# Sixteen copies of a table of taps in DRAM: each of four transfers writes a quarter of the table into all copies, in place of the whole table into four of them

## The chip, the cores and the metric

The kernel runs on one core of one Trainium2 chip. The metric is the device time of the program in microseconds (us), as the median of several runs. Inside the profile, times are microseconds from the start of the profiled span. The engines are TensorE (PE for its matmuls, PEld for its weight loads), VectorE (DVE), ScalarE (ACT), GpSimd (POOL) and SyncE (SP), which here only issues transfers. Sixteen DMA engines carry the transfers.

## What is computed

The input x is 4 sequences of 2048 rows of 512 channels, float32: 8192 rows in all. The reference is

```python
x = x + 0.5 * ffn(layernorm(x))            # a 512x512 linear map, given by sparse Fourier weights, and a bias
x = x + attn(layernorm(x))
x = x + 0.5 * ffn(layernorm(x))            # the same map again

def attn(x):
    h = layernorm(x, norm1_w, norm1_b)
    E = exp(-(tau * dt)[:, None] * t[None, :])          # 64 decaying exponentials over 2048 times
    K = mix @ E                                         # 512 channels x 2048 taps
    x = x + causal_convolution(h, K) + D * h            # per channel, along time
    g = layernorm(x, norm2_w, norm2_b)
    return x + fc2(gelu(fc1(g)))                        # 512 -> 2048 -> 512
```

The causal convolution is the part that uses the table of taps: for each channel, the first 128 values of its kernel K (with D added to the first) preceded by 127 zeros.

## The kernel before

The 8192 rows are 64 tiles of 128 rows, or 16 groups of 4 tiles. The program has three stages.

**First stage** (to about 384 us in the profile): the weights are prepared, and then a software pipeline goes over the tiles (`each_tile`). For every tile it computes the first `x + 0.5*ffn`, writes the result x1 to DRAM (`store`, L443 to 445, one 1 MB transfer for a group), normalizes it again to u, and leaves u on the chip as pairs of float16 halves (`pair_up`, L889 on ACT, counted by the semaphore `u_paired`). The input x of a later group comes in by `load` (L447 to 452).

**Second stage** (about 384 to 590 us): the convolution, in 64 blocks of 8 channels (`OBLOCKS`, counted by `o`). For each block, PE computes the states of the 128-row tiles (`states`, L1800), DVE runs a scan over the tiles (L1396), POOL multiplies by the mixing weights (`mix`, L746), ACT and DVE split the states into float16 halves (`state_part`, L959; `low_part`, L1403), and PE computes the output of the block: `inside` (L1809, 24 matmuls whose weights are a Toeplitz matrix of taps) and `between` (L1818). `y_psum` counts finished blocks. The Toeplitz matrices come from DRAM by `load_taps(o)`, L482, two transfers for each block (256 KB and 128 KB). Their 128 partitions are rows of the same table, shifted by one tap from one partition to the next. These transfers read from sixteen copies of the table, `taps_dram`, each partition from the copy `partition // 4` of its half.

**Third stage** (from about 590 us): fc1, gelu, fc2 and the second ffn, group by group, on PE nearly without a pause.

**The copies.** The table `taps_one` is made once, early in the first stage: 64 blocks x 255 taps x 16 values of float16, 522,240 bytes. `copy_taps(i)`, called four times with i from 0 to 3, copies it into the sixteen rows of `taps_dram`.

**The order on SP.** All transfers are issued by SP, in program order, and all are on one queue. Around the change the order is: `store` and `load` of group 12 (the load is the last one of x, for group 15), the four calls of `copy_taps`, then `store` of groups 13, 14 and 15, each behind a wait for its x1 (`x1_ready`). Then:

```python
sp.wait_ge(taps_copied, 16 * 4)      # all four copies have landed
sp.wait_ge(ffn_psum, TILES)
load_taps(1)
sp.wait_ge(u_paired, TILES)          # the taps' buffers 0, 2 and 3 are used by the first stage until here
load_taps(0)
load_taps(2)
load_taps(3)
```

After that the loop over `o` from 4 on waits for `y_psum` and loads the taps of block `o`; stores of y and loads of later weights stand between them.

**Who waits.** `inside(o)` on PE waits for `taps_loaded` of its buffer; before blocks 0 and 2 it also waits for zeros that POOL writes (L739). ACT waits once, ahead of its first `state_part`, until all stores of x1 have landed (`x1_stored`, shown at L959). POOL, ACT and DVE of the second stage are otherwise chained only to PE's `states`.

Of the kernel before, what the change touches and what calls it, by code (L numbers as in the profile page):

```python
# [42 lines left out]
OC = 8  # L43
OBLOCKS = C // OC
# [10 lines left out]
TAPROWS = 2 * P - 1  # L55
COPIES = 16
# [10 lines left out]
def build(nc, x, wr, wi, ffn_bias, fc1t, fc2t, fc1b, fc2b, n1w, n1b, n2w, n2b, dskip, mixt, log_tau, log_dt,  # L67
# [3 lines left out]
    taps_one = nc.dram_tensor("taps_scratch", (OBLOCKS, TAPROWS, 2 * OC), F16, kind="Internal").ap()  # L71
    taps_dram = nc.dram_tensor("taps_copies", (COPIES, OBLOCKS * TAPROWS * 2 * OC), F16, kind="Internal").ap()
# [4 lines left out]
    with ExitStack() as ctx:  # L77
# [114 lines left out]
        at2, at4, size = 2 * REG, 4 * REG, GT * C  # L192
# [200 lines left out]
        def _(sp):  # L393
# [40 lines left out]

            def copy_taps(i):

                some, size = COPIES // 4, OBLOCKS * TAPROWS * 2 * OC
                sp.dma_start(taps_dram[i * some:(i + 1) * some, :],
                             bass.AP(tensor=taps_one.tensor, offset=0, ap=[[0, some], [1, size]]))\
                  .then_inc(taps_copied, 16)  # L440


# [22 lines left out]
            for i in range(4):  # L465
                copy_taps(i)
# [52 lines left out]
            for o in range(4, OBLOCKS):  # L519
# [10 lines left out]
                blk, i = divmod(o - 5, per)  # L530
# [1440 lines left out]
```

## Time and profile before

| | us |
|---|---|
| median of 3 runs | 2061.05 |
| lowest and highest run | 2059.68 and 2068.64 |
| span of the profiled execution | 2059.4 |

The profiled execution's own time is not given apart from its span; the span is from its first to its last instruction, and the median of the runs is 1.65 us above it. The profile page has busy times by engine, the chain of work that ended last (followed back from the last instruction), and the costliest groups of instructions. The trace also answers for a stretch of time: the instructions in order of time, the same chain in order of time, and the share of the sixteen DMA engines that was busy, with the bytes that they moved.

### The profile page before, as it was taken

The page shows a single profiled execution, that of the slowest core. Times are in us where ns is not written, and L with a number is a line of the kernel's source. Part 1 is how long each engine was busy: PE and PEld are TensorE (multiplying, and loading weights), DVE is VectorE, ACT ScalarE, POOL GpSimd, SP SyncE. Part 2 cuts the span into 40 slices and gives each one's busy share as a digit, 9 for nine tenths or more (in the row PEclk, how much of TensorE's full clock was granted, in tenths as well). Part 3 has the DMA queues.
Part 4 walks back from the last instruction along what each step waited for, and adds up shares of the span by engine and source line. Part 5 has one row for each costly group of instructions (what it writes and reads, how often), then busy time and mean ns, then how long its engine had stood idle before and what let it go on. Part 6 is the DMA issues. An engine that isn't in the chain of part 4 may idle for free.

```text
span 2059.4 us, 34609 instructions
## 1 busy us (share of the span) xinstructions
PE 1892.3 (92%) x12416; PEld 1188.8 (58%) x12416; DVE 1379.5 (67%) x2392; ACT 918.5 (45%) x1525; POOL 966.9 (47%) x674
## 2 busy tenths in 40 slices
PE   7888878199847999999999999999999999999999
PEld 6443334077636566575756657576665756656574
DVE  4789999468884666656576665666656566665663
ACT  3577778355644234242533424244332424433250
POOL 0688778254434254343535434254443525444351
PEclk9999999599988999999999999999999999999999
DMA  7153333359993323233231322323133222313321
GB/s 256 62 185 123 122 123 154 145 147 307 260 340 77 62 57 78 56 76 86 63 66 53 78 67 73 77 62 68 51 78 78 81 59 62 72 54 70 77 42 42
DMA packets 282957, 210.63 MB, mean 102 GB/s; under 512 B 193059, under 2 KB 227491, under 8 KB 280996
## 3 DMA queue, kind: packets, MB, share of 16 engines
q1 hardware_dynamic: 282788, 208.35, 37.0%
q8 instruction: 111, 1.82, 0.4%
q14 instruction: 58, 0.47, 0.1%
HBM read 103.97 MB, written 66.56 MB: 83 GB/s over the span
## 4 chain that ended last, share of the span: by engine, by line
PE 77%; DVE 9%; issue 4%; SPq 3%; DMA 3%; ACT 2%; POOL 2%; another core or an unknown queue 0%; DVEq 0%; ACTq 0%; POOLq 0%
PE psum L1895 32%; PE psum L1851 29%; PE psum L1758 9%; PE psum L1809 3%; SPq L445 2%; DVE bn L1189 2%; PE psum L1721 1%; PE psum L1800 1%; DVE arena L1346 1%; PE psum L1818 1%; DVE ring L1396 1%; DVE va L1182 1%; DMA taps<-taps_copies 1%; POOL arena L663 1%; DVE taps L1318 1%
## 5 line engine op out<-in xcount | busy, mean ns | idle before, releaser
L1895 PE MATMUL psum<-arena 128*128 128x512 f16 x3072 | 668.3, 379 | 0.0
L1851 PE MATMUL psum<-arena 128*128 128x256 f16 x5376 | 598.1, 273 | 40.2 <-DMA arena<-taps 33.6
L1851 PEld LDWEIGHTS psum<-arena 128*128 128x128 f16 x5376 | 525.1, 98 | 116.5 <-issue 42.4
L1895 PEld LDWEIGHTS psum<-arena 128*128 128x128 f16 x3072 | 300.6, 98 | 355.6
L1758 PE MATMUL psum<-m_parts,taps 128*128 128x512 f16 x1536 | 358.6, 390 | 46.4 <-DVE taps L1318 43.3
L778 POOL TENSOR_SCALAR arena<-ring,sc 128x512 f16<-128x512 f32 x192 | 297.9, 1563 | 152.8 <-ACT ring L1032 147.7
L1758 PEld LDWEIGHTS psum<-m_parts,taps 128*128 128x128 f16 x1536 | 151.0, 100 | 227.2 <-issue 67.3
L643 POOL TENSOR_TENSOR va<-va,mhalf 128x4 f32<-128x4 f32 x47 | 48.2, 1025 | 470.8 <-DVE va L1182 470.3
L1046 ACT ACTIVATE ring<-psum 128x256 f32<-128x256 f32 x96 | 36.8, 383 | 355.1 <-PE psum L1851 344.7
L1616 DVE SCALAR_TENSOR_TENSOR arena<-ring,sc,arena 128x512 f16<-128x512 f32 x192 | 177.7, 925 | 11.8 <-POOL arena L778 11.8
L778 POOL TENSOR_SCALAR arena<-spare,sc 128x512 f16<-128x512 f32 x64 | 99.2, 1562 | 182.5 <-ACT spare L1032 180.5
L1032 ACT ACTIVATE ring<-ring,b1p,sc 128x256 f32<-128x256 f32 x192 | 135.1, 704 | 52.9 <-DVE ring L1611 43.6
L746 POOL TENSOR_TENSOR ring<-ring,spare 128x512 f32<-128x512 f32 x64 | 88.9, 1390 | 117.7 <-DVE ring L1396 117.7
L1000 ACT ACTIVATE arena<-arena,va 128x512 f32<-128x512 f32 x64 | 50.3, 810 | 201.7 <-DVE arena L1504 201.7
L1567 DVE SCALAR_TENSOR_TENSOR arena<-psum,sc,arena 128x512 f32<-128x512 f32 x64 | 47.7, 745 | 134.1 <-PE psum L1895 134.0
L1809 PEld LDWEIGHTS psum<-arena,taps 128*128 128x128 f16 x1536 | 106.2, 169 | 46.0 <-issue 25.4
L1809 PE MATMUL psum<-arena,taps 128*128 128x64 f16 x1536 | 105.1, 227 | 29.6 <-DMA taps<-taps_copies 29.6
L1560 DVE SCALAR_TENSOR_TENSOR arena<-psum,sc,arena 128x512 f32<-128x512 f32 x64 | 48.1, 751 | 115.1 <-PE psum L1758 115.0
L965 ACT ACTIVATE arena<-psum,sc 128x512 f32 (+1 forms) x64 | 77.7, 1215 | 70.2 <-PE psum L1818 70.2
L762 POOL TENSOR_TENSOR arena<-arena,b1s 128x512 f32<-128x512 f32 x64 | 100.9, 1606 | 15.4 <-DVE arena L1504 15.4
L1611 DVE TENSOR_TENSOR ring<-psum,ring 128x256 f32<-128x256 f32 x96 | 40.7, 424 | 77.8 <-PE psum L1851 77.7
L1396 DVE TENSOR_TENSOR_SCAN ring<-spare,psum 128x512 f32<-128x512 f32 x64 | 77.6, 1214 | 20.3 <-PE psum L1800 19.9
(192 smaller groups left out, 2457.0 us busy)
## 6 DMA issues: line engine op xcount, KB each, us to landing
arena<-in_x SPq DMA_DIRECT2D x16, 1024.0 KB, 7.3
x_scratch<-arena SPq DMA_DIRECT2D x16, 1024.0 KB, 5.3
taps<-taps_copies SPq DMA_DIRECT2D x64, 256.0 KB, 4.2
y_scratch<-arena SPq DMA_DIRECT2D x32, 512.0 KB, 6.1
arena<-y_scratch SPq DMA_DIRECT2D x15, 1024.0 KB, 6.0
arena<-x_scratch SPq DMA_DIRECT2D x15, 1024.0 KB, 5.5
out<-arena SPq DMA_DIRECT2D x15, 1024.0 KB, 4.4
taps<-taps_copies SPq DMA_DIRECT2D x64, 128.0 KB, 4.9
```

The source lines that it names most:

```text
L746: pool.tensor_tensor(ring[:, i, :].rearrange("p (c t) -> p c t", c=OC), ring[:, i, :].rearrange("p (c t) -> p c t", c=OC), mix_s[:, bass.d ...
L762: pool.tensor_tensor(rbuf[par][:, j, :], rbuf[par][:, j, :], fc2_bias, ALU.add)\
L778: pool.tensor_scalar(hid[:, 0, p if lower else HP + p, :], h32[p % 3][:, 0 if lower else 1, :], scale(S_H), None, ALU.mult).then_inc(h_hig ...
L965: act.activation(stage[:, bass.ds((o - blk * (BLK // OC)) * OC, OC), :], bank(4 + i).rearrange("p (c t) -> p c t", c=OC), ACT.Copy, scale= ...
L1000: act.activation(ybuf[:, j, :], ybuf[:, j, :], ACT.Identity, scale=va[:, 1, j:j + 1], bias=va[:, 2, j:j + 1]).then_inc(z2_ready, 1)
L1032: act.activation(h32[p % 3][:, 0 if lower else 1, at], src, ACT.Gelu, scale=scale(C_W1), bias=b1p[:, p:p + 1] if lower else b1p[:, HP + p: ...
L1396: dve.tensor_tensor_scan(ring[:, i, :], carry[:, :], bank(i), 0.0, ALU.mult, ALU.add)\
L1616: dve.scalar_tensor_tensor(out=hid[:, 1, hc, :], in0=h32[p % 3][:, 0 if lower else 1, :], scalar=scale(S_H), in1=hid[:, 0, hc, :], op0=ALU ...
L1758: last = pe.matmul(dst, act_parts[:, a, k, :], m_parts[:, b, k, :], start=(n == 0), stop=(n == 3 * KC - 1 and not bias))
L1809: pe.matmul(bank(4 + i)[:, c * TILES:(c + 1) * TILES], taps[:, i, :, a, c], u_part(o, b, c, TILES), start=(c == 0 and n == 0), stop=False, ...
L1851: last = pe.matmul(chain(p), w1_sb[i][:, a, k, p * P:(p + 1) * P], gt[:, 4 * i + 2 * b + k, :], start=start and n == 0, stop=stop and n == ...
L1895: last = pe.matmul(bank(4 + j % 2), hid[:, a, hc, j * P:(j + 1) * P], w2_sb[:, b, hc, :], start=(p == 0 and not lower and n == 0), stop=(p ...
```

## The change

`copy_taps` alone changes. Before, call i copied the whole table (one source row, read four times with a step of zero) into rows 4i to 4i+3 of the copies. Now, call i copies the i-th quarter of the table (130,560 bytes, read sixteen times with a step of zero) into the same quarter of all sixteen rows. The number of transfers, the bytes of each, the semaphore and the place in SP's order stay.

```diff
             def copy_taps(i):
 
-                some, size = COPIES // 4, OBLOCKS * TAPROWS * 2 * OC
-                sp.dma_start(taps_dram[i * some:(i + 1) * some, :],
-                             bass.AP(tensor=taps_one.tensor, offset=0, ap=[[0, some], [1, size]]))\
+                size = OBLOCKS * TAPROWS * 2 * OC
+                piece = size // 4
+                sp.dma_start(taps_dram[:, i * piece:(i + 1) * piece],
+                             bass.AP(tensor=taps_one.tensor, offset=i * piece, ap=[[0, COPIES], [1, piece]]))\
                   .then_inc(taps_copied, 16)
```

## Rows read from the trace of the kernel before

**Rows 1.** The page: span, busy time by engine, and the chain that ended last.

```profile
span 2059.4 us, 34609 instructions
...
PE 1892.3 (92%) x12416; PEld 1188.8 (58%) x12416; DVE 1379.5 (67%) x2392; ACT 918.5 (45%) x1525; POOL 966.9 (47%) x674
...
PE 77%; DVE 9%; issue 4%; SPq 3%; DMA 3%; ACT 2%; POOL 2%; another core or an unknown queue 0%; DVEq 0%; ACTq 0%; POOLq 0%
```

**Rows 2.** That chain in order of time, 355 to 420 us: start, us, what.

```profile
364.16 33.21 SPq L445
...
397.44 3.98 another core or an unknown queue
...
401.44 0.62 SPq L482
...
403.06 0.91 SPq L482
...
404.01 7.76 DMA taps<-taps_copies
...
411.91 1.68 PE psum L1809 x24
```

**Rows 3.** Stretches by time: start:end, us, granted PE clock, DMA share, GB/s.

```profile
317.00:322.00 5.00, 1.00 0.98 289
...
364.00:397.00 33.00, 0.59 0.25 109
...
400.00:412.00 12.00, 0.50 0.71 222
...
463.00:618.00 155.00, 0.92 1.02 302
```

**Rows 4.** SP's transfers in order of time, 295 to 420 us: start, us, line, operation.

```profile
316.92 0.38 SPq L452 DMA_DIRECT2D arena<-in_x  x1
317.35 3.19 SPq L438 DMA_DIRECT2D taps_copies<-taps_scratch  x4
```

**Rows 5.** Issues of transfers, whole span: count, size of each, median us to landing.

```profile
x_scratch<-arena SPq DMA_DIRECT2D x16, 1024.0 KB, 5.3
...
taps<-taps_copies SPq DMA_DIRECT2D x64, 128.0 KB, 4.9
taps_copies<-taps_scratch SPq DMA_DIRECT2D x4, 2040.0 KB
```

**Rows 6.** The four stores of x1 (L445) issued between 300 and 420 us.

```profile
DMA to landing us min/median/max: 5.2/50.6/70.4
```

**Rows 7.** All engines in order of time around the second stage's start: start, us, engine, line.

```profile
382.77 1.07 ACT L889 ACTIVATE arena<-taps 128x512 f32<-128x512 f32 x1 [0.79 <-DVE taps L1325]
382.88 1.80 POOL L739 MEMSET taps<- 64x2048 f16 x1 [2.02 <-DVE taps L1325]
383.90 4.42 PE L1800 MATMUL psum<-arena,to_state 128*128 128x512 f16 x12 [22.34 <-ACT arena L889]
...
385.39 3.61 DVE L1396 TENSOR_TENSOR_SCAN ring<-spare,psum 128x512 f32<-128x512 f32 x3 [1.16 <-PE psum L1800]
386.83 1.04 POOL L746 TENSOR_TENSOR ring<-ring,spare 128x512 f32<-128x512 f32 x1 [2.14 <-DVE ring L1396]
...
409.20 1.09 ACT L959 ACTIVATE spare<-ring 128x480 f16<-128x480 f32 x2 [25.36 <-DMA x_scratch<-arena]
409.84 0.66 DVE L1403 TENSOR_TENSOR spare<-ring,spare 64x480 f16<-64x480 f32 x1 [20.83 <-ACT spare L959]
```

**Rows 8.** The 128 loads of taps (L482), whole span.

```profile
DMA to landing us min/median/max: 3.1/4.6/8.9
```

**Rows 9.** DVE in order of time: the first look at group 15's x.

```profile
331.54 1.27 DVE L1189 BATCH_NORM_STATS2 bn<-arena 128x6 f32<-128x512 f32 x2
```

**Rows 10.** Last two loads of x (L452).

```profile
DMA to landing us min/median/max: 7.2/7.5/7.9
```

**Rows 11.** DMA queues from 322 to 345 us: packets, MB, share of 16 engines.

```profile
q8 instruction: 1, 0.02, 0.3%
q14 instruction: 2, 0.02, 0.2%
```

## The prediction

> **What bounds the kernel now.** I read the page first. PE is busy for 92% of the span, and the chain that ended last runs 77% through PE [rows 1]; the change touches no PE work, so it can only act where that chain leaves PE. SP's queue and DMA together have 6% of the chain, so I followed the chain in order of time across the only place where copied taps are first needed, the border between the first two stages. What it shows there [rows 2]: SP spends 33.21 us, from 364.16 on, in issuing one store of x1 (L445). Then 3.98 us pass until the wait for the copies ends, SP issues the first loads of taps, the load of block 0 lands 7.76 us after its issue, and PE begins `inside(0)` at 411.91.
>
> The question is why the store took 33 us to issue, when such stores land 5.3 us after their issue at the median [rows 5]. I looked at the DMA engines by stretches. From 364 to 397 exactly 0.25 of the sixteen were busy, moving 109 GB/s [rows 3], and nothing but the copies was being moved. So four engines work and twelve idle, each of the four at 109/4 = 27.2 GB/s. Each of the four transfers has four destination rows in the code. If different transfers used different engines, more than four would be busy; so each transfer gives one row to one engine, and all four transfers go to the same four. The bytes agree: 4 x 2040 KB [rows 5] is 8.36 MB, and at 109 GB/s that is 76.7 us. Issued at 317.35 [rows 4], ended at 401.4 [rows 2]: 84 us, of which the first 5 belong to the load of x ahead of them (it lands 7.2 to 7.9 us after its issue [rows 10], that is by 324.8) and some to the stores between.
>
> The stores of groups 13 to 15 spread over all sixteen engines, and on four of them they stand behind the copies: of the stores issued in this stretch one landed after 70.4 us, and the median is 50.6 [rows 6]. ACT's first `state_part` waits 25.36 us for them, until 409.20 [rows 7]. I read the 33 us issue as the same queue being full. So three things hang on the four engines: SP, ACT and, through the loads of taps, PE. PE has waited since the end of its first states, at 383.90 + 4.42 = 388.3 [rows 7].
>
> **The change, part by part.** The four transfers keep their bytes, their count and their place. Their issue (3.19 us for four [rows 4]) I cost at no change: no instruction is added, and SP has no other work then until the store of group 13.
>
> *The copies.* Each transfer now has sixteen destination rows. By the rule just read (a row to an engine) it uses sixteen engines, a quarter of a table copy for each. Each engine then carries 8.36/16 = 0.52 MB; at 27.2 GB/s that is 19.2 us, so the copies run from about 323 to 342. That sixteen such streams run as fast as four is not shown: the trace has no stretch in which a DRAM-to-DRAM copy fills all engines. Bound it by the rows: at best 19.2 us. At worst what is moved is held to half of what a saturated stretch shows here, since a copy both reads and writes DRAM: 302 GB/s over 155 us [rows 3], so 151 GB/s, and 8.36/0.151 = 55 us, to 378. I take 19.2, because the nearest row, the copies themselves, shows engines at full pace beside each other. Even at 378 the loads of block 0, issued at 384, would find the engines free but for a part of the stores, each of which at 302 GB/s needs 3.5 us. So this term is hidden at both ends, by the 42 us of first stage that remain after 342.
>
> *The last store and the wait for the copies.* With an empty queue the store of group 15 needs 0.4 us to issue, as the load before the copies did (0.38 [rows 4]), not 33.21; it lands at about 364.2 + 5.3 = 369.5. The 3.98 us wait is gone, as the copies ended before. The loads of block 1 go out right after the store, at 365, hidden under the first stage's tail.
>
> *What is late next.* SP then waits for `u_paired`. The last `pair_up` ends at 382.77 + 1.07 = 383.84 [rows 7]; nothing before it depends on the copies. SP issues the two loads of block 0 at 383.9 and, with 0.62 to 0.91 us for an issue [rows 2], at about 384.7. The second is the 128 KB one, which lands after 4.9 us at the median [rows 5], so at 389.6; all loads of taps lie between 3.1 and 8.9 us [rows 8], which gives 387.8 to 393.6. PE's own states end at 388.3 and the zeros are written by 382.88 + 1.80 = 384.7 [rows 7], so `inside(0)` starts between 388.3 and 393.6; I take **389.7**, with 0.1 us of issue.
>
> *The other chain to block 0.* `between(0)` needs the split states. The mixed state 0 is there at 386.83 + 1.04 = 387.9; ACT needs about 0.55 us (1.09 for two), until 388.5; DVE is in its three scans until 385.39 + 3.61 = 389.0 and then needs 0.66, until 389.7 [rows 7]. PE gets to `between(0)` 1.68 us after 389.7 [rows 2], at 391.4. So this chain stays 1.7 us off the path. The stores that ACT waited for have landed 18 us before. If the loads came at once, this chain would be next, at much the same time.
>
> *What follows.* All transfers of the loop are issued behind `y_psum`, so behind PE's blocks, and so is the later stretch in which DMA is saturated (463 to 618, share 1.02 [rows 3]): it moves as a whole, with the same backlog in it. The clock of PE at the stage's start is at its lower level in both kernels (0.50 ahead of 412, 0.59 over 364 to 397 [rows 3]); for that I set nothing, with 1 us to either side.
>
> *Sum.* 411.9 - 389.7 = 22.2 us earlier; at the bounds 18.3 (393.6) and 23.6 (388.3). The span would go from 2059.4 to 2037.2. The median of the runs lies 1.65 us above the span, so the time goes from 2061.05 to **2038.9**.
>
> **The rivals.**
>
> *The first stage's tail is held up by full engines.* After the change all sixteen are full for 20 us, from 323 to 342, not four. One load of x goes ahead of the copies; DVE first needs it at 331.54 [rows 9]. If its packets were mixed with the copies' instead of going first, it could land at 342, 10.5 us late. Three packets of code were loaded between 322 and 345 [rows 11]; a row of 65 KB or so at 27.2 GB/s occupies an engine for 2.4 us (65 KB is my estimate, half of a quarter row), and three such waits are 7.2 us. Against it: the load was in by 324.8 before, also where four engines had copies right behind it [rows 4, 10]. Gain left: 22.2 - 7.2 or - 10.5, so 2046 to 2049.4.
>
> *The copies end no sooner.* Either sixteen rows still share four engines, or sixteen readers of one quarter and writers to rows 522,240 bytes apart collide in DRAM, and the total stays at 109 GB/s. Then the copies end near 400 as now, the stores and loads stand behind them, and the time is 2061. Against it: four readers of the same row ran at 27.2 GB/s each, with the same distance between their rows [rows 3]. The Trainium skill (DMA: Bandwidth & Descriptors, Latency and other measured facts) speaks for it: it has copies between DRAM tensors at 207 GB/s in each direction with rows 512 KiB apart, and at 103 GB/s with rows 4 MiB apart. By its first figure the copies would take 40 us, to 363, and the sum above stays; by its second 81 us, to 404, and the gain is gone. No row here decides between sixteen streams and four.
>
> *Slower: the split goes by pieces of a row and not by rows.* A row must be cut into pieces to be moved, and a row is now a quarter as long. If engines were dealt by those pieces, a transfer with fewer pieces would get fewer engines. With two engines at 27.2 GB/s the copies take 154 us, from 323 to 477, the wait for them ends 75 us later than at 401.4, and PE with it: 2136. It decides as soon as fewer than four engines' pace is left. Against it: four engines for four rows is what the stretch from 364 shows, and loads with 64 rows of one piece each had the engines at 0.71 from 400 to 412 [rows 3].
>
> *The gain is given back later.* For it: DMA is saturated from 463 on. Against it: nothing there is issued at a fixed time. If half came back, the time is 2050.
>
> **How the numbers follow.** The forecast has 0.85, the held-up tail 0.06, no sooner end 0.04, slower 0.03, given back 0.02. A measurement of this kernel can tell some 0.5%, 10.3 us, from no change. The forecast and most of the held-up tail are beyond it: faster 0.90. No sooner end, half given back and the worst of the held-up tail: same 0.07. Slower 0.03. The range takes the forecast's bounds, 2037.5 to 2042.8, 1 us for the clock, some us for the spread of the runs (9 us between the lowest and the highest of three), and reaches up over the held-up tail: 2034 to 2049.
>
> **What would show it.** Right: the DMA share near 1 for about 20 us from 323 on and low from 345 to 384 but for the stores; the store of group 15 issued in 0.4 us; ACT's wait for the stores gone; the first loads of taps issued at 365 and 384, `inside(0)` near 389.7, and every later part of the chain earlier by the same 22 us. Wrong: a share of 0.25 still, or under 0.25, after 345; copies that last into 384; `pair_up` ending later than 383.8; or blocks that wait longer for taps than before, so that the third stage begins less than 18 us earlier.

## The result and the profile after

The changed kernel takes 2037.21 us (median of 4 runs, 2034.20 to 2038.47), the kernel before 2062.86 us in the runs beside it (4 runs, 2059.68 to 2068.64). The ratio is 0.9875, with a 95% interval of 0.9859 to 0.9890: about 26 us less. The profiled execution has a span of 2036.7 us, 22.8 us under that of before [rows 1].

The first view to read is SP's transfers in order of time (start, us, line, operation), which answers to [rows 4] and to the first row of [rows 2].

```profile
319.10 0.38 SPq L453 DMA_DIRECT2D arena<-in_x  x1
319.53 3.51 SPq L439 DMA_DIRECT2D taps_copies<-taps_scratch  x4
335.67 31.06 SPq L446 DMA_DIRECT2D x_scratch<-arena  x3
366.83 22.96 SPq L483 DMA_DIRECT2D taps<-taps_copies  x8
```

The last of the three stores starts 31 us after the first, as x1 becomes ready, and no longer holds SP: loads of taps go out right behind it, at 366.83, where before they began at 401.44. The stretches show why (granted PE clock, DMA share, GB/s; compare [rows 3]).

```profile
325.00:351.00 26.00, 0.94 1.01 342
351.00:356.00 5.00, 1.00 0.95 364
356.00:366.00 10.00, 1.00 0.03 12
366.00:386.00 20.00, 0.58 0.24 72
```

The share is 1.01 over these 26 us, where it was 0.25. The four copies (L439) were issued from 319.53 on, the last of them by 322.4, and landed after

```profile
DMA to landing us min/median/max: 13.7/20.9/29.6
```

The longest is that of the last one, so the copies end at about 352. The stretch from 351 to 356 is the stores of groups 13 and 14, and from 356 on the engines are idle: the copies are over 34 us before the last pair is written, where before they ended 17.6 us after it. The stores of x1 issued between 300 and 400 us wait for the copies at most once (compare [rows 6]).

```profile
DMA to landing us min/median/max: 4.9/5.2/19.0
```

The border itself is seen in the chain of waits (start, us, what; compare the later rows of [rows 2]).

```profile
385.00 1.08 ACT arena L890
386.08 0.05 issue
386.13 4.45 PE psum L1801 x12
390.58 1.47 PE psum L1810 x24
```

`pair_up` ends at 386.08, PE computes its first states, and goes straight on to the matmuls with taps. No transfer, no SP and no wait of PE is left between. In PE's own rows, in order of time, the matmuls with taps stand first as they were in the kernel before, with their wait in brackets, then as they are now, with the states ahead of them:

```profile
411.91 1.68 PE L1809 MATMUL psum<-arena,taps 128*128 128x64 f16 x24 [23.60 <-DMA taps<-taps_copies]
```

```profile
386.13 4.45 PE L1801 MATMUL psum<-arena,to_state 128*128 128x512 f16 x12 [22.37 <-ACT arena L890]
390.42 1.63 PE L1810 MATMUL psum<-arena,taps 128*128 128x64 f16 x24
```

From the last pair to the first matmul with taps (390.42 in the order of time; the chain cuts at 390.58) it is 4.35 us; before, it was 411.91 - 383.84 = 28.07 us [rows 2, 7]. That is 23.7 us less. The spans differ by 22.8, because in this execution the first stage ended 2.2 us later (386.07 against 383.84), and the rest of the program ran 1.3 us shorter. The 2.2 us are there before a copy is issued: SP's row ahead of the copies is at 319.10 against 316.92 [rows 4]. In the twelve other profiled executions of this study the last pair is written between 383.4 and 389.3 us where nothing held up the first stage, in kernels of either form, so it is taken as scatter of the first stage, whose cause was not looked for.

### The profile page after: what moved, and what is told of

Read it like the earlier page. It is cut to its first block, busy times and chain, and to the rows that moved or that the text cites. A ratio compares the mean times of both kernels' runs of the same rounds, so it can differ in the third digit from the quotient of the medians.

```text
span 2036.7 us, 34588 instructions
## 1 busy us (share of the span) xinstructions
PE 1891.8 (93%) x12395; PEld 1190.0 (58%) x12416; DVE 1379.0 (68%) x2392; ACT 919.2 (45%) x1525; POOL 966.9 (47%) x674
## 4 chain that ended last, share of the span: by engine, by line
PE 77%; DVE 10%; issue 5%; ACT 3%; DMA 2%; POOL 2%; SPq 1%; DVEq 0%; ACTq 0%; POOLq 0%
PE psum L1896 33%; PE psum L1852 28%; PE psum L1759 9%; PE psum L1810 3%; DVE bn L1190 2%; PE psum L1722 1%; PE psum L1801 1%; DVE arena L1347 1%; PE psum L1819 1%; DVE ring L1397 1%; DVE va L1183 1%; POOL arena L664 1%; DVE taps L1319 1%; DVE mv L1177 1%; DVE bn L1355 1%
## 5 line engine op out<-in xcount | busy, mean ns | idle before, releaser
L785 POOL TENSOR_TENSOR arena<-arena,half_bias 128x512 f32<-128x512 f32 x64 | 87.3, 1364 | 5.5 <-DVE psum L1543 5.5
```

Of the source, the lines that this page charges most:

```text
L785: pool.tensor_tensor(rbuf[par][:, j, :], rbuf[par][:, j, :], half_bias[:, :], ALU.add)\
```

## The experiments

All edits are against the changed kernel or the kernel before, as named. Where a kernel was run in several rounds, a ratio against the kernel before stands beside its time; a time without a ratio is a single run. The kernel before had medians of 2061.3 to 2063.1 us beside them.

**The copies over eight rows** (from the changed kernel).

```diff
-                piece = size // 4
-                sp.dma_start(taps_dram[:, i * piece:(i + 1) * piece],
+                piece, some = size // 2, COPIES // 2
+                at, row = (i % 2) * piece, (i // 2) * some
+                sp.dma_start(taps_dram[row:row + some, at:at + piece],
-                             bass.AP(tensor=taps_one.tensor, offset=i * piece, ap=[[0, COPIES], [1, piece]]))\
+                             bass.AP(tensor=taps_one.tensor, offset=at, ap=[[0, some], [1, piece]]))\
```

> Each of the four copies writes half of the table into eight rows. Theory (a destination row to a DMA engine; the copies cost nothing once they end before the first stage does): DMA share 0.5 while only copies run, copies from about 325 to 365 us (8.36 MB over eight engines at 27.2 GB/s is 38 us, more if the streams slow each other as sixteen did), the store of group 15 issued in 0.4 us, and the same time as with sixteen rows, 2037 +- 3 us. Rival (the number of engines does not follow the rows): share 0.25 or 1.0. Rival (less time in the copies is worth something by itself, not only by its end): a time in between, near 2045 to 2050 us.

It took 2036.77 us. From 340 to 350 us, with only copies moving, half of the engines were busy, and at 360 us the copies were over (stretch, us, clock, DMA share, GB/s):

```profile
340.00:350.00 10.00, 1.00 0.53 228
358.00:360.00 2.00, 1.00 0.62 241
360.00:361.00 1.00, 1.00 0.15 65
```

So the number of engines follows the number of rows, and copies that take a third longer than with sixteen rows (about 36 us in place of 27) cost nothing. At 228 GB/s each of the eight moved about 28 GB/s, no less than each of four.

**The copies over two rows** (from the kernel before: eight transfers, each the whole table into two rows).

```diff
-                some, size = COPIES // 4, OBLOCKS * TAPROWS * 2 * OC
+                some, size = COPIES // 8, OBLOCKS * TAPROWS * 2 * OC
...
-            for i in range(4):
+            for i in range(8):
                 copy_taps(i)
...
-            sp.wait_ge(taps_copied, 16 * 4)
+            sp.wait_ge(taps_copied, 16 * 8)
```

> Eight copies, each of the whole table into two rows. Theory (a row to an engine, always the same ones): two engines busy, share 0.125, copies take 8.36 MB / (2 x 27.2 GB/s) = 154 us, from about 323 to 477 us, so the first matmul with taps comes near 487 us and the time is about 2061 + 76 = 2137 us. Rival (engines are dealt by the pieces of a row, of which the whole table has as many as before, or different transfers use different engines): share 0.25 or more, copies end by 401 us, 2061 us or less.

It took 2145.99 us. The share was 0.13 in the first stage, two engines of sixteen, although the pieces of a row are as before; and eight transfers in a row did not spread over more. The chain (start, us, what) shows what hangs on them:

```profile
369.58 41.51 SPq L445
411.10 0.04 issue
411.14 69.71 SPq L445
480.85 0.06 issue
480.91 0.02 SPq L485
480.92 2.86 another core or an unknown queue
...
485.94 7.89 DMA taps<-taps_copies
493.82 0.14 issue
493.96 1.68 PE psum L1809 x24
```

SP stands in two stores until 480.9, waits for the copies until 483.8, and the loads land 10 us after that. The time is 9 us over the 2137 expected; the first stage of this execution ended 5.4 us later than that of before (389.28 against 383.84).

**One transfer in place of four** (from the changed kernel: the whole table into all sixteen rows, called once, with SP's wait for the copies set to one transfer).

```diff
-                sp.dma_start(taps_dram[:, i * piece:(i + 1) * piece],
-                             bass.AP(tensor=taps_one.tensor, offset=i * piece, ap=[[0, COPIES], [1, piece]]))\
+                sp.dma_start(taps_dram,
+                             bass.AP(tensor=taps_one.tensor, offset=0, ap=[[0, COPIES], [1, size]]))\
```

> One transfer of the whole table into all sixteen rows instead of four of a quarter. Theory (a row to an engine, whatever the pieces of a row): sixteen engines, copies from about 323 to 342-352 us as with the quarters, three issues less on SP, the same time: 2037 +- 3 us. Rival (engines are dealt by pieces, or four transfers side by side are needed to fill the engines): share well under 1 and copies that last beyond 352 us, or into the border at 386 us and a time above 2040 us.

2036.0 us; from 323 to 350 us the share is 1.00 at 339 GB/s. The pieces, and the cut into four, do not matter; the sixteen rows do.

**The quarters after the stores** (from the changed kernel: the four calls of `copy_taps` moved behind the loop over the stores of groups 13 to 15).

```diff
-            for i in range(4):
-                copy_taps(i)
             for q in range(1, 4):
                 store(GROUPS - 4 + q, QUADS - 1, q)
+            for i in range(4):
+                copy_taps(i)
```

> The quarters into sixteen rows, but issued after the stores of groups 13 to 15. Theory (what counts is whether the copies end before the border at 386 us): copies from about 370 to 391-398 us, then the loads of taps, first matmul with taps near 399 to 406 us instead of 390.4, so 9 to 16 us over the changed kernel: 2046 to 2053 us, still 8 to 15 us under the kernel before. Rival (the gain is the free queue of the stores, not the end of the copies): no more than 2040 us. It also shows how long the copies take on sixteen engines with little beside them: 19 to 27 us.

2052.14 us, 0.9956 of the kernel before (0.9944 to 0.9968). The gain shrinks as soon as the copies reach over the border. SP's waits from 360 to 460 us (line, what it waited for, total, times, longest):

```profile
SPq L483 <- DMA taps_copies<-taps_scratch: 28.4, 1, 28.4
```

The first copy was issued at 364.37, the wait ended at 396.4, and PE began with taps at 402.33, 5.9 us later and 18.7 us after the last pair. That is 14.3 us more than the 4.35 of the changed kernel, and the medians differ by 14.9.

**The old copies after the stores** (from the kernel before, the same move).

> The old copies (whole table into four rows), issued after the stores of groups 13 to 15. Theory: four engines, 8.36 MB at 109 GB/s, 77 us from about 368 to 445 us; and since no store stands behind them, the first matmul with taps comes 6 us after the copies' end, as with the late quarters (402.3 after 396.1), and not 11 us after it, as in the kernel before (411.9 after 401.0): 451 us, so 2061 + 39 = 2100 us. Rival (the 11 us are the old form's own): 456 us and 2105 us.

2099.30 us. The same row reads:

```profile
SPq L482 <- DMA taps_copies<-taps_scratch: 78.1, 1, 78.1
```

The two rows are the price of the two forms with little beside them: 78.1 us against 28.4 us, that is 107 GB/s on four engines and 294 on sixteen. PE begins with taps at 451.98, again 5.9 us after the wait, at 446.04. In the kernel before it was 411.9 - 401.4 = 10.5 us [rows 2], with three stores queued behind the copies on the four engines. The two kernels differ in the order of stores and copies alone, so of the 23.7 us that the change took from the border 4.6 go with the stores in front of the loads, and most of the rest with the end of the copies, 17.6 us after the last pair.

**The quarters between the stores of groups 14 and 15** (from the changed kernel).

```diff
+            for q in range(1, 3):
+                store(GROUPS - 4 + q, QUADS - 1, q)
             for i in range(4):
                 copy_taps(i)
-            for q in range(1, 4):
-                store(GROUPS - 4 + q, QUADS - 1, q)
+            store(GROUPS - 1, QUADS - 1, 3)
```

> The quarters issued between the stores of groups 14 and 15. Theory (the copies cost nothing as long as they and the last store end before the loads of block 0 are issued at about 384 to 387 us): copies from about 356 to 383 us, the last store landing by 386 us, the first matmul with taps 4 to 6 us after the last pair is written, and the time of the changed kernel, 2037 +- 3 us. Rival (other work of the first stage's last 30 us suffers from full engines): 2043 us or more.

2038.29 us. The engines were full from 352 to 384 us (0.99 at 315 GB/s), the last pair was written at 385.43, and PE waited 0.35 us for the taps (PE in order of time: start, us, line, and the wait ahead):

```profile
390.31 1.66 PE L1811 MATMUL psum<-arena,taps 128*128 128x64 f16 x24 [0.35 <-DMA taps<-taps_copies]
```

That is the edge: copies that end with the first stage cost nothing that this run shows, and full engines in the last 30 us of the first stage do not slow it.

**Three of the old copies early** (from the kernel before: one behind the load of each of groups 1, 2 and 3, the fourth where all four stood).

```diff
                 store(g, 0, g)
                 load(g, 0, g)
+                copy_taps(g - 1)
...
-            for i in range(4):
-                copy_taps(i)
+            copy_taps(3)
```

> The old copies (whole table into four rows), but three of them issued behind the loads of groups 1, 2 and 3, where there are hundreds of us to spare, and only the fourth where all four stood. Theory: the last copy runs on four engines for 19 us, from about 323 to 343 us, nothing is late at the border, and the time is that of the changed kernel, 2037 +- 3 us, if the first stage's loads of x bear a wait of up to 19 us. Rival (rows spread over all engines are worth something in themselves): 2061 us. Rival (x loads get stuck behind the copies on four engines): above 2045 us, with DVE waiting for x between 130 and 230 us.

2054.21 us, 0.9962 (0.9949 to 0.9975). The first theory missed by 17 us, and the second rival held. The border was nearly as short as with the quarters: 400.49 to 405.64, 5.2 us. But the last pair came 16.7 us later than in the kernel before, and 14.3 us of that are two waits of DVE in front of its first looks at a group of x (DVE in order of time: start, us, line, what it waited for):

```profile
179.86 1.29 DVE L1189 BATCH_NORM_STATS2 bn<-arena 128x6 f32<-128x512 f32 x2 [6.88 <-DMA arena<-in_x]
...
205.29 1.29 DVE L1189 BATCH_NORM_STATS2 bn<-arena 128x6 f32<-128x512 f32 x2 [7.44 <-DMA arena<-in_x]
```

A copy holds four engines for 19 us (2.09 MB at 109 GB/s), a group lasts 17.8 us, and the next load of x has to pass the same four engines; its longest landing is 22.5 us. So moving three of the copies took away the late end, 23 us at the border, and put a cost of 14 to 17 us where loads of x have to pass the four engines.

**The old copies on ACT's queue** (from the kernel before: `copy_taps` issued by ACT, in its slot for the first tile of group 13).

```diff
-                sp.dma_start(taps_dram[i * some:(i + 1) * some, :],
+                act.dma_start(taps_dram[i * some:(i + 1) * some, :],
...
+                if early == (13, 0):
+                    act.wait_ge(taps_stored, 32)
+                    for i in range(4):
+                        copy_taps(i)
```

> The old copies (whole table into four rows), issued by ACT on its own queue at the same time, so that the stores of x1 on SP's queue do not stand behind them. Theory (the end of the copies sets the border; what stood behind them in the queue adds some us): the store of group 15 is issued in 0.4 us, ACT's wait for the stores of x1 is gone, but SP still waits for the copies until about 401 us; the loads of block 0 then land at once and not behind three stores, near 408 us instead of 411.8: about 2057 us, with 0 to 4 us lost for ACT's four issues. Rival (the stuck queue was the cause, and the wait for the copies would be hidden): 2039 us.

2101.09 us, 1.0190 (1.0174 to 1.0205): 40 us slower, and neither theory had it. ACT issued the copies a little ahead of SP's last load of x, not behind it. Of the waits from 320 to 410 us (who waited for what: total, times, longest) this is the row of DVE:

```profile
DVE bn L1191 <- DMA arena<-in_x: 65.3, 1, 65.3
```

The load landed after 79.2 us, and the whole first stage stood: its last pair came at 451.2 us. The border behind it was short, as PE began with taps at 455.23. In the transfers' rows from 336 to 384 us (queue, packets, MB, share of the engines) the two queues have the same number of packets:

```profile
q10 hardware_dynamic: 86, 5.03, 24.2%
q1 hardware_dynamic: 86, 0.18, 0.9%
```

Queue 10 is ACT's with the copies, 58 KB a packet; queue 1 is SP's with the load, 2 KB a packet. On the four engines a packet of the one went with a packet of the other, so the load got 3% of the bytes and ended with the copies. The question that this run was to answer (copies or stuck stores) it does not; the two runs with copies behind the stores do.

**PE kept busy before the border, five matmuls a tile** (from the changed kernel, matmuls whose results nobody reads).

```diff
+            for n in range(TILES - 8, TILES):
+                pe.wait_ge(u_paired, n)
+                for _ in range(5):
+                    pe.matmul(bank(1), m_parts[:, 0, 0, 0:P], m_parts[:, 0, 0, :], start=True, stop=True)
             pe.wait_ge(u_paired, TILES)
```

> The changed kernel, with matmuls of no use on PE between 364 us and the border, five for each tile still to be paired, into a bank that is free there. Theory (after the change the border is bound by PE's twelve matmuls of the states, 4.45 us at the lower clock, and no longer by a transfer): the granted clock before the border is near 1.0 and the states take 2.3 to 2.6 us, so that the first matmul with taps starts up to 2 us earlier, unless the load of block 0, which has landed by 390.4 us, comes in later than that: 0 to 2 us under the changed kernel. Rival (the load of block 0 or the scans bind as well): no difference from the changed kernel, with PE waiting for taps or for DVE.

2049.03 us, 0.9935 (0.9921 to 0.9949), 10 us slower than the changed kernel beside it. At the border nothing moved: the granted clock was 0.92 from 375 to 386 us, but 0.50 from 387 to 390, and the states took 4.50 us. The loss is later, in the last stage, at every second group, where the loop jumps back. PE's waits from 640 us on, this kernel first, then the changed kernel on the same chip:

```profile
PE psum L1856 <- issue: 12.1, 5, 2.6
```

```profile
PE psum L1852 <- issue: 3.8, 5, 1.0
```

Two stores of the output (start, us, line) are 92.65 us apart here, and 89.80 us in the changed kernel; five times the difference is 14.3 us, that of the two profiled spans:

```profile
902.79 0.39 SPq L597 DMA_DIRECT2D out<-arena  x1
995.44 0.39 SPq L597 DMA_DIRECT2D out<-arena  x1
```

```profile
901.40 0.39 SPq L597 DMA_DIRECT2D out<-arena  x1
991.20 0.39 SPq L597 DMA_DIRECT2D out<-arena  x1
```

**Sixteen short matmuls a tile** (the same, `range(16)` and 256 columns each).

> The changed kernel with matmuls of no use before the border again, now sixteen short ones (256 columns) for each of eight tiles, so that PE is busy most of that time, and with 256 PE instructions more (weight loads and matmuls) than the changed kernel in place of 80. Theory for the border: with five the clock fell to 0.50 in front of the states (0.92 from 375 to 386, 0.50 from 387 to 390), and the states took 4.50 us; if the denser row keeps the clock at 1.0, the states take 2.3 to 2.6 us, and the first matmul with taps comes 0 to 2 us earlier, depending on the load of block 0. Theory for the 14 us that the five cost later: they come from where the 80 instructions moved PE's code, at the jump back of the last stage's loop (92.6 us for every second group in place of 89.8); with 256 instructions of 64 bytes the code moves by 16 KB, the size of one transfer of code, and the 89.8 us return: 2034 to 2038 us. Rival (matmuls before the border cost something later in themselves): 2045 to 2052 us again.

2038.31 us, 0.9874 (0.9856 to 0.9893). The 89.8 us are back (901.30 to 991.07), with 256 PE instructions more and not 80, and the wait is 3.9 us. So matmuls before the border cost nothing later in themselves; that the place of PE's code in memory does is what both runs fit, and the fetch of it was not seen by itself. At the border the clock now stayed at 1.00 from 366 to 396 us, and PE in order of time (start, us, line, the wait ahead) shows:

```profile
387.48 2.88 PE L1801 MATMUL psum<-arena,to_state 128*128 128x512 f16 x12 [0.54 <-ACT arena L890]
...
391.13 1.67 PE L1810 MATMUL psum<-arena,taps 128*128 128x64 f16 x24 [0.76 <-DMA taps<-taps_copies]
```

The states take 2.88 us, and then PE waits 0.76 us for the load of block 0. From the last pair to the taps it is 3.71 us, 0.6 us under the changed kernel's 4.35 (4.97 in the repeated run below): less than a run can tell, and the next bound is already the load.

**The changed kernel again**, on the chip of the run with five matmuls.

> The changed kernel again, on the chip of the runs beside it: 2037 us, 0.9875 of the kernel before (interval 0.986 to 0.989).

2039.13 us, 0.9891 (0.9876 to 0.9906). No version here is faster than the changed kernel beyond the intervals.

## Why the prediction was right, and where it missed

*What bounds.* The four engines, the stuck store and the late loads were read from the share of 0.25, and the runs with eight, two and sixteen rows show the rule behind it: as many engines as destination rows, the same engines for every transfer (0.53, 0.13, 1.00). One reading on the way was off, without consequence: the stores of groups 13 to 15 stood behind the copies and not between them. From 324.8, when the load of x has landed, to 401.4 it is 76.6 us, and the bytes alone make 76.7.

*The term of the copies was too small.* It was 19.2 us at the pace of four engines, to 342; it was about 27 us, to 352, and 28.4 us of waiting when the copies stood last. Four engines moved 109 GB/s [rows 3], 27 each, and eight 228, about 28 each. Sixteen moved 342 with stores among it, 21 each, and 294 where the copies stood last, 18 each. A packet of 65,280 bytes of the copies took 2.41 us at the median with four and with eight engines, 3.04 us in the changed kernel and 3.33 us where sixteen engines copied last. So the streams do slow each other, and "engines at full pace beside each other" held for four and eight and not for sixteen. The worst bound, 55 us, was twice too far. The step cost nothing, as the prediction said that it would: it had set 42 us of first stage against it. The quarters between the last two stores show that there was room: with the engines full until 384, some 30 us later, the time was the same. The Trainium skill (DMA: Bandwidth & Descriptors, Latency and other measured facts) has 207 GB/s in each direction for copies of another shape with rows 512 KiB apart, by estimate 40 us here. This copy, with rows 510 KiB apart, wrote 294 GB/s, so the measurement decides against that figure for it.

*The store and the wait* went as reckoned: 0.4 us to issue, the loads of block 1 at 366.83, right behind it. ACT's first `state_part` waits 4.14 us for POOL's mix, and no longer 25.36 us for the stores.

*What is late next was named wrong.* The load of block 0 was to bind, with `inside(0)` 5.9 us after the last pair. It landed earlier: PE waited for nothing at the border and was still in its states, 4.45 us at the lower clock, the other end of the stated interval (4.5 us after the last pair). The denser row of matmuls shows the load's own time: 3.7 us after the last pair. The landing of 4.9 us [rows 5] is the median over the loop, where other transfers are under way; here, on engines idle from 376 to 386 us (share 0.00), the two loads of block 0 landed 3.3 to 3.4 us after their issue, near the minimum of 3.1 [rows 8]. The landing was taken 1.6 us too long, and the border came out 1.5 us too long with it.

*The rest moves as a block.* It did: the third stage's first products start at 606.12 and not 628.61, 22.5 us earlier. The first taps were 21.5 us earlier (390.42 and not 411.91), so 1.0 us came on top in between. The rows show the granted clock behind it, which the prediction had at its lower level in both kernels, with 1 us to either side. In the kernel before, PE had stood for 23.6 us, the granted clock was 0.50 until about 418 us, and the first two blocks took 3.61 and 3.05 us. In the changed kernel PE went on from the states without a pause, the clock was 1.00 from 390 us on, and the two blocks took 2.77 and 2.57 us, 1.3 us less.

*The sum.* 22.2 us were forecast; the border gave 23.7, the rest of the program 1.3, the first stage's scatter took 2.2 back in this execution, and the medians of the runs give 25.6. 2038.9 us was forecast, 2037.2 measured. That they are this close is in part luck: the forecast started from 2061.05, and the kernel before had 2062.86 in the runs beside the result, from which the forecast gain leads to 2040.7.

*The rivals.* The held-up tail did not come: the last load of x still landed in 7.1 to 7.9 us (compare [rows 10]), ahead of the copies, and from SP's issue of that load to the last pair it is 66.97 us (319.10 to 386.07), where it was 66.92 (316.92 to 383.84). Its mechanism is real where a load stands behind or beside copies: 14.3 us in the run with three early copies, 65 us of waiting with the copies on ACT's queue. That the copies end no sooner, and that engines are dealt by pieces, is refuted by the runs with two, eight and sixteen rows. Nothing was given back later: from the third stage's first products to the end it is 1430.5 us, and was 1430.8.

## What to carry to other kernels

Read the share of busy DMA engines before the bytes: a share of exactly 4/16 under a long transfer said here that its outermost dimension, four rows, set its time, and whatever was queued behind it waited on those few engines alone. Then ask when the transfer must have ended, not how long it takes: here 27 and 36 us were worth the same as long as they ended with the first stage, and an end 62 us after it (446 against 384) cost 62 us (2099 against 2037). A stuck issue of an innocent transfer (33 us for a store that needs 0.4) points to what stands in front of it in the queue.

## What the runs showed of the hardware that was not expected

- Sixteen DRAM-to-DRAM streams moved 18 GB/s each (294 in all), where four moved 27 each (109 in all) and eight about 28 each (228 in all).
- Transfers of two queues on the same engines took turns packet by packet, as their counts show: 86 packets of 2 KB went with 86 of 58 KB, and a 1 MB load took 79.2 us.
- 80 more PE instructions ahead of the last stage's loop went with 10 us more in it (92.65 in place of 89.80 us for a group where the loop jumps back), and 256 with nothing; the cause was not seen by itself.
- After rows of five matmuls with 1.2 to 1.4 us between them the granted clock fell to its lower level (0.50, 1.2 GHz) in the states; after rows of sixteen short ones with 0.5 to 0.8 us between them it stayed at the upper one (1.00, 2.4 GHz).
